# A gated recurrence: reset gate in two PSUM banks, sigmoid by halves, projections behind the candidate

## The diff under test

The reset gate's PSUM region is spread over two banks, one for each half of the features: `bank[q]` and `bank[6 + q]` for the pair of parity q. Its product is written by a loop of its own that signals after each half, its sigmoid is done as two instructions of 128 columns, and VectorE waits for each half on its own. The seeding of the reset gate, and the addition of the conditioning for the second pair, are two instructions too. The projection passes that stood ahead of the candidate's product (4 of 18 in each step) now stand behind it. Banks 6 and 7 held the routing count's product and the rows that are turned at the end; the count moves to spare columns of bank 6, with its read moved to step 3, and the turned rows to bank 0.

```diff
+        def r_half(q, o):
+            return (bank[q], bank[6 + q])[o][:, 0:2 * B].rearrange("p (s b) -> p s b", s=2)
+        count_bank = bank[6][:, D:D + E]
...
+            def prod_r(t, q, s):
+                for k in range(K):
+                    pe.wait_ge(h_ready, 2 * t + k + 1)
+                    for o in range(K):
+                        mm = pe.matmul(r_half(q, o)[:, s, :], wm[:, U_R, k, o * P:(o + 1) * P], h[:, s, half(k)],
+                                       start=False, stop=k == K - 1, skip_group_check=True)
+                        if k == K - 1:
+                            mm.then_inc(r_mm, 1)
...
-                            if more and s == 0:
-                                pe.wait_ge(x_lo, n + 2)
-                                project_x(0, n + 1, 1 - q, xn, 0, 4)
-                            if more and s == 1:
-                                project_x(1, n + 1, 1 - q, xn, 6, 10)
+                        if g == 0:
+                            prod_r(t, q, s)
+                            continue
...
                     if more and s == 0:
-                        project_x(0, n + 1, 1 - q, xn, 4).then_inc(proj_mm[0], 1)
+                        pe.wait_ge(x_lo, n + 2)
+                        project_x(0, n + 1, 1 - q, xn).then_inc(proj_mm[0], 1)
                         project_x(1, n + 1, 1 - q, xn, 0, 6)
                     if more and s == 1:
-                        project_x(1, n + 1, 1 - q, xn, 0 if start else 10).then_inc(proj_mm[1], 1)
+                        project_x(1, n + 1, 1 - q, xn, 0 if start else 6).then_inc(proj_mm[1], 1)
                         project_x(2, n + 1, 1 - q, xn).then_inc(proj_mm[2], 1)
+                    if isinstance(t, int) and t == 3:
+                        pe.wait_ge(before_read, 1)
...
             def seed(g, q, t):
-                act.wait_ge((r_sig, z_sig, c_tanh)[g], t if g == 0 else t + 1)
+                if g == 0:
+                    act.wait_ge(r_sig, 2 * t)
+                    for o in range(K):
+                        a = act.activation(r_half(q, o), v2[:, 0, o, :, :], ACT.Copy)
+                    a.then_inc(seeded[0], 1)
+                    return
+                act.wait_ge((r_sig, z_sig, c_tanh)[g], t + 1)
...
+                        elif g == 0:
+                            for o in range(K):
+                                act.wait_ge(r_mm, 2 * t - 1 + o)
+                                act.activation(rg[:, o, :], r_half(q, o)[:, s, :], ACT.Sigmoid).then_inc(r_sig, 1)
...
                     dve.wait_ge(h_ready, 2 * t + 2)
-                    dve.wait_ge(r_sig, t)
                     for k in range(K):
+                        dve.wait_ge(r_sig, 2 * t - 1 + k)
                         dve.tensor_tensor(rg[:, k, :], rg[:, k, :], hp[:, half(k)], ALU.mult).then_inc(rh_ready, 1)
...
+                    if t == 3:
+                        dve.wait_ge(before_mm, 1)
+                        dve.tensor_copy(before[:, :], count_bank).then_inc(before_read, 1)
```

More of the change, by code:

```diff
@@ L194, in build @@
         total_ready, before_mm, slots_ready = sem("total_ready"), sem("before_mm"), sem("slots_ready")
+        before_read = sem("before_read")
         v_mm, v_ready = sem("v_mm"), sem("v_ready")
@@ L439, in _ @@
             gates = [bank[0:2], bank[2:4], bank[4:6]]
-            MISC, TR = bank[6], bank[7]
+            TR = bank[0]
             def prod32(dst, w, rhs, start=False, ready=None):
@@ L464, in early_rec, with prod_split @@
                 prod_split(bank[(6, 4, 2)[n % 3]], S_REC, split_of(xrs_of(n))).then_inc(rec_mm, 1)
-            def prod_split(bk, m, rhs, first=0, last=6 * K, seeds=False):
+            def prod_split(bk, m, rhs, first=0, last=6 * K, seeds=False, dst=None):
                 passes = [(o, k, a, b) for o in range(K) for k in range(K) for a, b in ((HI, HI), (HI, LO), (LO, HI))]
                 for o, k, a, b in passes[first:last]:
-                    mm = pe.matmul(pair_of(bk)[:, o, :, :], wr_of(m)[:, m % 3, a, k, o * P:(o + 1) * P], rhs(b, k),
-                                   start=not seeds and (o, k, a, b) == (0, 0, HI, HI), stop=False, skip_group_check=True)
+                    mm = pe.matmul(dst(o) if dst else pair_of(bk)[:, o, :, :],
+                                   wr_of(m)[:, m % 3, a, k, o * P:(o + 1) * P], rhs(b, k),
+                                   start=not seeds and (k, a, b) == (0, HI, HI) and (o == 0 or dst is not None), stop=False, skip_group_check=True)
                 return mm
@@ L486, in _ @@
             pe.wait_ge(prime_set, 1)
-            for g in ORDER:
+            for bk in (bank[2], bank[4], bank[0], bank[6]):
                 for part in range(2):
-                    pe.matmul(gates[g][0][:, part * D:(part + 1) * D], zeros_r[:, 0:P], zeros_r[:, :],
+                    pe.matmul(bk[:, part * D:(part + 1) * D], zeros_r[:, 0:P], zeros_r[:, :],
                               start=part == 0, stop=True, skip_group_check=True)
@@ L501, in count_before @@
                 pe.wait_ge(total_ready, 1)
-                pe.matmul(MISC[:, 0:E], lower[:, :], total[:, :], start=True, stop=True).then_inc(before_mm, 1)
+                pe.matmul(count_bank, lower[:, :], total[:, :], start=False, stop=True, skip_group_check=True).then_inc(before_mm, 1)
             def turn_rows(t):
@@ L518, in project_x @@
                         pe.wait_ge(v_ready, (1, 2, 3)[g])
-                return prod_split(gates[g][q], (S_R, S_Z, S_H)[g], x, first, last, seeds)
+                return prod_split(gates[g][q], (S_R, S_Z, S_H)[g], x, first, last, seeds,
+                                  (lambda o: r_half(q, o)) if g == 0 else None)
+            def prod_r(t, q, s):
[6 more added lines that the diff above has]
+                            mm.then_inc(r_mm, 1)
             def pair_a(n, q):
@@ L868, in pair_a @@
                             act.wait_ge(proj_mm[g], 1)
+                        elif g == 0:
+                            for o in range(K):
+                                act.wait_ge(r_mm, 2 * t - 1 + o)
+                                act.activation(rg[:, o, :], r_half(q, o)[:, s, :], ACT.Sigmoid).then_inc(r_sig, 1)
                         else:
                             act.wait_ge(mm, t)
-                        act.activation(dst[:, :, :], pair_of(gates[g][q])[:, :, s, :], f).then_inc(done, 1)
+                        if g > 0:
+                            act.activation(dst[:, :, :], pair_of(gates[g][q])[:, :, s, :], f).then_inc(done, 1)
                         if isinstance(t, int) and t == T - 1 and g == 1:
@@ L902, in seed_first @@
                 act.wait_ge(v_mm, ORDER.index(g) + 1)
-                conditioning(g, lambda k: pair_of(gates[g][0])[:, k, :, :]).then_inc(seeded[g], 1)
+                conditioning(g, lambda k: pair_of(gates[g][0])[:, k, :, :] if g else r_half(0, k)).then_inc(seeded[g], 1)
             def keep_v(g):
@@ L1097, in _ @@
             gates = [bank[0:2], bank[2:4], bank[4:6]]
-            MISC = bank[6]
             dve.memset(zeros[:, :], 0.0).then_inc(zeros_set, 1)
@@ L1141, in place @@
                 if part == 0:
-                    dve.wait_ge(before_mm, 1)
-                    link(dve.tensor_copy(before[:, :], MISC[:, 0:E]))
+                    dve.wait_ge(before_read, 1)
                     link(dve.tensor_tensor(count3, count3, before[:, :].unsqueeze(2).broadcast_to([P, E, T]),
@@ L1184, in add_cond @@
                 bk = gates[g][q]
+                if g == 0:
+                    for o in range(K):
+                        a = dve.tensor_tensor(r_half(q, o), r_half(q, o), v2[:, 0, o, :, :], ALU.add)
+                    a.then_inc(cond_in[0], 1)
+                    return
                 dve.tensor_tensor(bk[:, :], bk[:, :], v2[:, g, :, :, :].rearrange("p k s b -> p (k s b)"),
```

## The program it belongs to

```python
def step(h, xs):
    xzt, xrt, xht = xs                      # x @ W_z, x @ W_r, x @ W for this step
    z = sigmoid(xzt + h @ U_z + vz)         # vz, vr, vh: conditioning, the same in all steps
    r = sigmoid(xrt + h @ U_r + vr)
    hh = tanh(xht + r * h @ U + vh)
    return (1.0 - z) * h + z * hh
...
# second layer: tokens are routed to 16 experts by a hash and a running count
pos = take_along_axis(cumsum(onehot), e_idx) - 1
...
# third and fourth layer: two more recurrences over 64 steps
```

## Baseline

| | |
|---|---|
| time, median of 3 | 776.59 us (776.4 to 779.82) |
| profiled execution | 776.68 us, span 775.0 us |
| PE busy | 761.2 us (98%) |
| DVE busy | 620.6 us (80%) |
| ACT busy | 500.2 us (65%) |
| granted TensorE clock, mean | 0.999 |
| 100 to 200 us of the span: PE, DVE, ACT busy | 100.00, 78.13, 56.70 us |
| chain that ended last | PE 93%, DVE 3%, DMA 2%, ACT 1%, issue 1% |
| PE or its weight loads waiting for the multiplied reset gate (10 to 400 us) | 0.7 us once, 1.2 us in 2 times |

### Profiler output for the unedited kernel

How to read it: one execution, slowest core, us unless ns; L and a number is a source line. 1 busy time by engine, 2 the same in 40 slices (tenths; PEclk the granted TensorE clock), 3 DMA queues, 4 the chain that set the end, 5 groups by cost and what they waited for, 6 DMA issues and landing times.

```text
span 775.0 us, 18588 instructions
## 1 busy us (share of the span) xinstructions
PE 761.2 (98%) x6182; PEld 742.2 (96%) x6182; DVE 620.6 (80%) x1439; ACT 500.2 (65%) x1196; POOL 227.7 (29%) x233
## 2 busy tenths in 40 slices
PE   8999999999999999999999999999999999999996
PEld 8999999999999999989999999998999999999996
DVE  5788777777777777769899998888888887787773
ACT  7455655555555555667777777765666766667663
POOL 2112664333333333400000000025343343444411
PEclk9999999999999999999999999999999999999999
DMA  9956675463333333266665676323345454555544
GB/s 334 333 136 172 178 194 147 122 189 81 81 81 82 81 82 82 74 177 188 195 195 167 190 207 173 99 75 103 83 92 114 82 94 110 99 112 117 121 82 69
DMA packets 119059, 104.44 MB, mean 135 GB/s; under 512 B 72674, under 2 KB 97769, under 8 KB 118882
## 3 DMA queue, kind: packets, MB, share of 16 engines
q1 hardware_dynamic: 107826, 78.19, 35.2%
q0 software_dynamic: 10608, 24.77, 15.8%
q10 hardware_dynamic: 576, 0.92, 0.3%
HBM read 54.30 MB, written 49.68 MB: 134 GB/s over the span
## 4 chain that ended last, share of the span: by engine, by line
PE 93%; DVE 3%; DMA 2%; ACT 1%; issue 1%; ACTq 0%; DVEq 0%; POOLq 0%; SPq 0%
PE bank L450 36%; PE bank L471 32%; PE bank L609 12%; PE bank L595 11%; PE bank L641 2%; DMA wc<-cmats 1%; DMA ein<-rows 1%; DMA yrow<-yrows,slot_i 0%; DMA rows<-ein,slot_i 0%; DMA yrows<-yo 0%; DVE xs L1475 0%; DVE rr L1463 0%; DVE pos L1149 0%; DVE bank L1185 0%; ACT h L1041 0%
## 5 line engine op out<-in xcount | busy, mean ns | idle before, releaser
L450 PE MATMUL bank<-h,wm 128*128 128x128 f32 x2032 | 248.7, 275 | 1.0 <-ACT h L1041 0.8
L450 PEld LDWEIGHTS bank<-h,wm 128*128 128x128 f32 x2032 | 237.4, 192 | 1.9 <-ACT h L1041 1.0
L471 PE MATMUL bank<-xsp,wr_g 128*128 128x256 f32 x1152 | 166.2, 289 | 0.0
L471 PEld LDWEIGHTS bank<-xsp,wr_g 128*128 128x128 f32 x1152 | 144.1, 189 | 0.0
L1634 POOL DMA_INDIRECT yrow<-yrows,slot_i x64 | 72.1, 1127 | 212.0 <-DMA yrows<-yo 191.4
L1588 POOL TENSOR_TENSOR xs<-xs,h 128x256 f32<-128x256 f32 x63 | 45.5, 723 | 184.9 <-DVE h L1334 176.9
L609 PEld LDWEIGHTS bank<-wvr,hidr 128*128 128x128 f32 x768 | 94.3, 192 | 1.2
L609 PE MATMUL bank<-wvr,hidr 128*128 128x256 f32 x768 | 94.6, 283 | 0.0
L595 PE MATMUL bank<-einr,wkr 128*128 128x512 f32 x384 | 90.1, 390 | 0.0
L595 PEld LDWEIGHTS bank<-einr,wkr 128*128 128x128 f32 x384 | 71.1, 188 | 14.1
L1597 POOL DMA_INDIRECT rows<-ein,slot_i x64 | 75.8, 1184 | 14.3 <-issue 11.5
(11 more groups left out here) (155 smaller groups left out, 1243.4 us busy)
## 6 DMA issues: line engine op xcount, KB each, us to landing
rows<-zeros SPq DMA_DIRECT2D x4, 2048.0 KB
wkv<-w_key SPq DMA_DIRECT2D x16, 512.0 KB, 4.3
wkv<-w_value SPq DMA_DIRECT2D x16, 512.0 KB, 5.0
out<-xs SPq DMA_DIRECT2D x31, 256.0 KB, 3.2
out<-h POOLq DMA_DIRECT2D x31, 256.0 KB, 4.2
turned<-quad SPq DMA_DIRECT2D x244, 32.0 KB, 1.8
ein<-turned SPq DMA_DIRECT2D x61, 128.0 KB, 2.1
ein<-rows SPq DMA_DIRECT2D x60, 128.0 KB, 2.9
```

What stands on the lines that cost most here:

```text
L450: mm = pe.matmul(dst(o), w[:, k, o * P:(o + 1) * P], rhs(k), start=start and o == 0 and k == 0, stop=k == K - 1, skip_group_check=True)
L471: mm = pe.matmul(pair_of(bk)[:, o, :, :], wr_of(m)[:, m % 3, a, k, o * P:(o + 1) * P], rhs(b, k), start=not seeds and (o, k, a, b) == (0, ...
```

## On the chip

The kernel needs nearly the same time, 0.32% more.

The changed kernel takes 780.5 us (median of 20 runs, 779.71 to 783.39), the one before 778.3 us in the 20 runs beside it (776.27 to 779.99). The ratio is 1.0032, interval 1.0023 to 1.0041: slower by about 2.5 us (the two medians lie 2.2 us apart). The profiled execution took 781.25 us, its span is 779.5 us.

A forecast was written before the change was run, and what follows sets the result against it. The matmul queue (TensorE) was taken to bound the kernel in the first recurrence. A gain of 2 us against a loss of 3 us summed to near zero, giving 777.5 us, range 775 to 781.

The forecast's parts named there:

- TensorE is full, so an earlier candidate gains nothing: First recurrence: TensorE has no hole in its 4.81 us step, so ending the candidate's product earlier only lengthens an unfelt wait.
- Fewer switches between kinds of matmul save 1 to 3 us: First recurrence, TensorE: dropping two extra switches between matmul kinds saves 0.02 to 0.05 us a step, over 62 steps.
- Waits that the four passes covered, 1 to 5 us: First recurrence: waits for the multiplied reset gate and new state, no longer covered by four projection passes, together 1 to 5 us.
- The routing work: In a few early steps VectorE's routing work makes its product late; TensorE waits perhaps 0.4 us in each of four.
- The just-in-time waits: Usual steps: VectorE's first product ends near 1.62 us, update product at 1.70; odd steps' new-state first half also just in time.
- VectorE is just in time in every step: VectorE, held by a subtraction until 1.34 us into the step, ends its first reset-gate product near 1.62, just in time.
- Seeding in two pieces makes the new state just in time in odd steps: Odd steps: two-piece seeding adds about 0.15 us, moving the new state's start from 4.29 to 4.44 us, just in time.
- The strongest way to the other side: Multiplied reset gate 0.1 us late in all 62 steps, uncovered: 6 us, or 783 us; slower by over 0.5% given 0.16.

## Looking back

### Why the prediction was right, and where its terms were off

**The main cause.** The kernel became slower by 0.32% because the four projection passes, which stood ahead of the candidate's product, were TensorE's reserve for the steps in which VectorE multiplies the reset gate late. Without them TensorE stands still 0.35 to 0.61 us longer in each of five early steps (running count and routing), 2.48 us in all. With the four passes put back in those five steps alone, their distances fell by 2.35 us and the ratio from 1.0032 (1.0023 to 1.0041) to 1.0013 (0.9999 to 1.0026). With them put back in every step, and the split reset gate kept, it was 1.0006 (0.9995 to 1.0018). In the trace eighteen passes stood behind the candidate's product in TensorE's program, and TensorE stood still ahead of it (0.33 us at 54.84 us in the changed kernel); it did not take the passes first. The Trainium skill, "TensorE: Matmul & The Clock Gate", section "Step-by-step: what each phase is for", says that matmuls stay in program order and only weight loads are pulled ahead. The trace agrees.

**"TensorE is full, so an earlier candidate gains nothing": right.** The candidate's product starts 1.79 instead of 2.26 us into the step, and the step stays at 4.80 us.

**"Fewer switches between kinds of matmul save 1 to 3 us": wrong, 0.1 us.** The 39 steps without a wait from 14 to 62 went from 4.803 to 4.800 us, 0.1 us in all. The prediction divided the length of each group of matmuls by their number, got 0.14 us for a pass among four and 0.121 for one among fourteen, and took the difference for the cost of a switch. Single starts show no such difference. In both traces the records of a float32 product start 0.11 us apart (266.60, 266.71, 266.83 in the changed kernel) and the passes 0.12 us apart (269.29, 269.41, 269.53), wherever they stand. Only the first pass of a group is marked early, 0.03 us behind the last record, and the second follows 0.20 us behind it. That moves about 0.08 us from the records' share to the passes' share and costs nothing.

**"Waits that the four passes covered, 1 to 5 us": right in size, 3.4 us in the trace, but partly by luck.** The routing work, priced at 0.4 us in each of four steps, cost 0.35 to 0.52 us. The rest was not counted: the running count cost 0.61 us, and nine more steps, in which VectorE does the two operations of the shifted mix of x, are 0.08 us longer than the usual 4.80, 0.7 us (0.6 us against the kernel before, which had one long step there). The just-in-time waits named for the usual steps did not come.

**"VectorE is just in time in every step": wrong for half of the steps.** The prediction held the start of VectorE's side work fixed against TensorE. But the earlier candidate's product lets the new state begin 0.98 us ahead of TensorE's next step in even steps, where it was 0.52 us, and VectorE's side work moves ahead with it. Only odd steps, where the tanh stands behind the seeds, are just in time. An addition of 0.41 us on VectorE in each of 38 steps of the changed kernel shows it: it cost 5.8 us (from the ratios 1.0106 and 1.0032 to the kernel before), and in the trace all of it came in the steps behind odd ones. In the kernel before the same additions cost nothing measurable (ratio 1.0004).

**"Seeding in two pieces makes the new state just in time in odd steps": no wait came of it as a rule.** The two pieces add 0.09 us, not 0.15 (from the first seed's start to the last one's end 1.20 us, 1.11 before), and the new state starts 0.47 us before TensorE's step, against 0.52 before. Once, at step 46, VectorE began the new state late and 0.33 us were lost. The trace shows VectorE idle for 0.45 us there, behind its own multiplication of update gate and tanh, and names nothing else it waited for. The same loss at the same step came with the passes in front and the reset gate split, so it does not belong to the order; its cause was not found.

**The strongest way to the other side, the multiplied reset gate 0.1 us late in every step and 783 us:** it did not come, because of the half sigmoid. With the order changed and the reset gate left whole in one bank, nearly every step was 0.24 us longer and the kernel took 1.5% more (interval 1.33% to 1.67%). So the change is two parts of opposite sign, and the larger is hidden in the sum. The Trainium skill, "PSUM — Partial Sum Buffer", section "PSUM bank collisions raise a hardware error", says that two engines in the same bank and group of 32 partitions at the same time raise an error, a ScalarE read against a TensorE write among them, even at different columns. That would be why the split comes with a second bank; no run here puts the halves in one bank.

The predicted 777.5 us lies below the measured 780.5 us, partly since the kernel before took 778.3 us in the runs beside it and not 776.59; the difference to it, forecast at 1 us slower, was 2.2 us by the medians and 2.5 us by the ratio. The number was right because the waits were about as large as forecast; the gain that was to offset them was 0.1 us and not 2, and so the time came out near the upper end of the range, 781.

### What to carry to other kernels

Independent work placed ahead of a product that waits for another engine cost nothing here when that engine was early, and paid when it was late; before moving it behind, look at the latest step, not the usual one, and keep it in front at least where side work delays the operand. In a step that the busiest engine fills, making the dependent chain shorter gained no time; it only bought slack, and here the slack came in even steps and not in odd ones. A change of two parts is best run in its parts: here the order alone cost 1.5%, the split alone 0.06% with an interval that holds zero, and the two together 0.32%.

### What was not expected of the hardware

The length of a group of matmuls divided by their number misleads by up to a fifth. Computed that way a float32 record took 0.106 us in a group of 16 and 0.108 in one of 24, and a float32r pass 0.14 us among four and 0.122 among eighteen. By single starts it was 0.112 and 0.118 us in all of them; the difference is the early mark of the first pass in each group (0.03 us behind the last record, where 0.11 or 0.12 would follow).

Between executions the granted clock differed at one place. Behind the first recurrence TensorE stands idle for 1.8 to 2.0 us until a transfer lands, in all seven traces. In four of them (both kernels with the added VectorE work, the one with the passes behind and the reset gate whole, the one with the passes in front and the reset gate split) the granted clock then fell to its lower level, 1.2 GHz, for a stretch: 0.83 on average from 330 to 340 us in the last of these, which by that mean is some 3.4 us at half speed. In the other three, the two main kernels among them, it stayed at 1.00. Behind step 63 the four needed 458.5 to 459.2 us and the three 457.1 to 457.3, so an execution with the fall was longer by 1.3 to 2 us, as much as the differences that were looked for here. What decides it is not shown.

A sigmoid of half the columns is no half: 128 columns took 0.277 us on average and 256 took 0.383 us, but two halves in a row span 0.50 us, and the first half could start 0.22 us sooner.
